# A different clock-raising preamble on TensorE, and one tile of a projection moved up on two engines

**Profile.** One profiled execution on the slowest core, in us unless ns is written; L12 is line 12 of the kernel. 1 busy time (PEld: TensorE's weight loads), 2 busy tenths in 40 slices (PEclk: granted clock), 3 DMA queues, 4 the chain that ended last, 5 costly groups with the idle time before them and its releaser, 6 DMA issues.

```text
span 1444.3 us, 19589 instructions
## 1 busy us (share of the span) xinstructions
PE 1402.5 (97%) x7273; PEld 1178.0 (82%) x7273; DVE 1047.5 (73%) x2087; ACT 715.2 (50%) x1124; POOL 46.5 (3%) x45
## 2 busy tenths in 40 slices
PE   7999999999899999999999999999999999999995
PEld 7998899999787777778777778777778777778774
DVE  4799998899637776667776667786667776544666
ACT  4988677877543444433444443343444333443322
POOL 0000000000000000000000000000000000000000
PEclk9999999999999999999999999999999999999998
DMA  6022111111233223333423232433224252001222
GB/s 218 30 88 74 59 60 59 60 45 59 93 83 88 58 67 74 98 105 96 125 58 75 72 109 61 144 95 81 71 76 117 59 146 59 14 17 30 59 56 62
DMA packets 110271, 111.94 MB, mean 78 GB/s; under 512 B 35936, under 2 KB 98144, under 8 KB 108256
## 3 DMA queue, kind: packets, MB, share of 16 engines
q1 hardware_dynamic: 109248, 109.88, 26.9%
q10 hardware_dynamic: 928, 0.79, 0.3%
HBM read 55.06 MB, written 31.46 MB: 60 GB/s over the span
## 4 chain that ended last, share of the span: by engine, by line
PE 86%; DVE 9%; issue 2%; ACT 2%; POOL 0%; POOLq 0%; DVEq 0%; ACTq 0%
PE upper L1140 28%; PE lower L1122 25%; PE lower L1140 18%; PE upper L396 7%; PE upper L353 3%; PE lower L363 2%; DVE logits L615 2%; DVE logits L609 2%; DVE pT_lo L603 1%; ACT logits L485 1%; PE lower L447 1%; PE lower L374 1%; ACT pT_hi L501 0%; PE upper L334 0%; DVE adjT_hi L592 0%
## 5 line engine op out<-in xcount | busy, mean ns | idle before, releaser
L1122 PE MATMUL lower<-adjT_hi,state_hi 128*128 128x512 f32 x768 | 302.8, 394 | 1.7 <-issue 1.7
L1122 PE MATMUL lower<-adjT_hi,state_lo 128*128 128x512 f32 x768 | 302.6, 394 | 0.0
L1415 DVE SCALAR_TENSOR_TENSOR reset<-reset,adj_rows 128x512 f32<-128x512 f32 x96 | 66.4, 691 | 168.7 <-ACT reset L1277 168.7
L1122 PEld LDWEIGHTS lower<-adjT_hi,state_hi 128*128 128x128 f32 x768 | 143.7, 187 | 37.5 <-issue 2.0
L1122 PEld LDWEIGHTS lower<-adjT_hi,state_lo 128*128 128x128 f32 x768 | 143.7, 187 | 35.4
L1241 ACT ACTIVATE aT_hi<-lower 128x512 fp32r<-128x512 f32 x96 | 57.2, 596 | 210.5 <-PE lower L1122 210.5
L1140 PE MATMUL upper<-aT_lo,gate_hi 128*128 128x512 f32 x384 | 151.8, 395 | 0.0
L1140 PE MATMUL upper<-aT_hi,gate_hi 128*128 128x512 f32 x384 | 151.7, 395 | 0.0
L1140 PE MATMUL upper<-aT_hi,gate_lo 128*128 128x512 f32 x384 | 151.7, 395 | 0.0
L1296 ACT ACTIVATE cand<-lower,bias 128x512 f32<-128x512 f32 x96 | 66.1, 688 | 137.8 <-DVE adj_rows L1434 103.6
L1267 ACT ACTIVATE adj_rows<-upper,bias 128x512 f32<-128x512 f32 x96 | 66.1, 688 | 133.2 <-PE upper L1140 130.3
(11 more groups left out here) (147 smaller groups left out, 3190.6 us busy)
## 6 DMA issues: line engine op xcount, KB each, us to landing
state_rows<-late_rows SPq DMA_DIRECT2D x256, 64.0 KB, 2.0
state_rows<-x_rows SPq DMA_DIRECT2D x8, 1024.0 KB, 7.0
adj_rows<-x_turned_rows SPq DMA_DIRECT2D x64, 128.0 KB, 3.4
x_in<-in_x_dram SPq DMA_DIRECT2D x7, 1024.0 KB, 5.6
x_rows<-x_rows SPq DMA_DIRECT2D x7, 1024.0 KB, 6.0
adj_rows<-late_rows SPq DMA_DIRECT2D x112, 64.0 KB, 2.0
out_dram<-x_rows SPq DMA_DIRECT2D x7, 1024.0 KB, 4.4
mixed_rows<-mixed SPq DMA_DIRECT2D x12, 512.0 KB, 2.6
```

The lines of the kernel that those rows point to most:

```text
L1122: last = nc.tensor.matmul(lower[q][:, :], w, m, start=(i == 0), stop=(i == len(prods) - 1))
L1415: nc.vector.scalar_tensor_tensor(out=reset[:, o, :], in0=reset[:, o, :], scalar=1.0, in1=hT[s][:, o, half(c)], op0=ALU.add, op1=ALU.mult). ...
```

**Starting point.**

| | before |
|---|---|
| time, median of 3 runs | 1447.65 us (1446.12 to 1447.82) |
| profiled execution, its own time | 1446.13 us |
| its span | 1444.3 us |
| TensorE busy in the span | 1402.5 us (97%) |
| VectorE, ScalarE busy | 1047.5 us, 715.2 us |
| mean granted TensorE clock | 0.993 |
| share of TensorE in the chain that ended last | 86% |
| TensorE busy from 20 to 25 us, granted clock | 1.71 us, 0.90 |
| TensorE busy from 25 to 30 us, granted clock | 4.24 us, 0.50 |
| TensorE busy from 40 to 80 us | 40.0 us |
| TensorE busy from 400 to 1444 us | 1029.3 us |
| first two low-part subtractions on VectorE (batch 0) | begin at 13.07 and 13.93 us, 0.69 us each |
| last weight column on VectorE | ends at 9.53 us |
| one score on ScalarE, 128x1024 | 1.15 us |
| one exponential on ScalarE, 128x1024 | 1.14 us |
| one copy of an h tile's high part | 0.36 to 0.38 us |

**Computes.**

```python
h = einsum('bnc,cf->bnf', x, W)
s1, s2 = einsum('bnf,f->bn', h, a1), einsum('bnf,f->bn', h, a2)
e = leaky_relu(s1[:, :, None] + s2[:, None, :], 0.2) * mask
att = softmax(e, axis=2)
y = elu(einsum('bij,bjf->bif', att, h) + beta * h)
x = layernorm(x + y)
...
x = layernorm(x + gated_steps(x, adj))     # three steps, 8 batches
```

**Change tried.** The preamble on TensorE has 20 products of 512 columns (the identity read four times through a broadcast view) in place of 44 of 128 columns. On ScalarE the copy of use 7 (the second h tile) stands ahead of the score of tile 0 instead of behind it. On VectorE the low part of use 7 stands ahead of the leaky ReLU and the mask of tile 0 instead of behind them.

```diff
-    WARM = 44
+    WARM = 20
...
         pe.wait_ge(minus_ready, 1)
+        wide_ident = minus_ident[:, :].rearrange("p (o m) -> p o m", o=1).to_broadcast([P, PER_BANK, P])
         for _ in range(WARM):
-            nc.tensor.matmul(shared.lower[3][:, 0:P], minus_ident[:, :], minus_ident[:, :], start=True, stop=True)
+            nc.tensor.matmul(shared.lower[3][:, :], minus_ident[:, :], wide_ident, start=True, stop=True)
...
         nc.scalar.activation(W_hi[:, :, :], W_ext[:, :, :], ACT.Copy).then_inc(W_hi_ready, 1)
-        for r in range(2, 7):
+        for r in range(2, 8):
             prep(0, 0, r)
         score(0, 0, 0)
-        prep(0, 0, 7)
         score(0, 0, 1)
...
         prep(0, 0, 6)
+        prep(0, 0, 7)
         leaky_relu(0, 0, 0)
         mask(0, 0, 0)
-        prep(0, 0, 7)
         prep(0, 0, 8)
```

**Outcome.** New time over old: 0.9965, so close to no change.

The kernel became faster. The ratio of the new time to the old is 0.9965 with a 95% interval of 0.9956 to 0.9974, which is 0.26% to 0.44% less. The medians are 1443.11 us (8 runs, 1441.29 to 1444.35) against 1446.88 us (8 runs, 1445.86 to 1449.35), 3.8 us less.

A forecast was written before the change was run, and what follows sets the result against it. The prediction took TensorE to bound the kernel from 40 us on, and before that a single chain of batch 0. Gains of 3.2 + 1.0 = 4.2 us gave 1443.4 us, range 1441.0 to 1446.0.

The forecast's parts named there:

- TensorE bounds the kernel from 40 us on: TensorE busy without a gap from 40 to 80 us, so what the first 40 us gain should reach the end nearly whole.
- the first part: Wider, shorter preamble on TensorE before x: s2 products start near 12.8 instead of 16.04 us, some 3.2 us earlier.
- the first half of x lands at 7.9 us and the chain then hangs on the second half: Start of batch 0: halves of x land about 7.9 and 10.3 us into the span; the later one sets the chain.
- the dense stream raises the clock midway: In the preamble, 20 products of 512 columns raise TensorE's clock partway, ending near 8.5 us; without the rise, 10.5 us.
- the second part: Second h tile's low part moved up: first transposition of probabilities gains about 1.4 us, about 1.0 surviving the low clock.
- The sum, 4.2 us: Whole kernel: 3.2 us from the earlier s2 products plus 1.0 us from the moved second h tile, giving 1443.4 us.
- The strongest way to a slower end: Preamble ends before x arrives, clock falls; transpositions and 18 s2 products at 1.2 GHz cost 4 us more than saved, 1449 us.

**Why the prediction came out as it did.**

**The main cause.** TensorE no longer works on its preamble after x has landed. Before, 44 products of 128 columns held it until 11.54 us; TensorE could begin on the first half of x at 9.10 to 9.19 us, as three profiles show in which it waited for the transfer (9.10 with the wide preamble alone, 9.19 in the second of two profiles of the changed kernel, 9.10 with no preamble). The cleanest test differs only in the number of narrow products, with the second h tile moved up in both: with 33 in place of 44 the preamble ends at 9.20 us, every later place is 2.0 us earlier, and the time is 1442.15 us in place of 1444.29. With the wide preamble alone, and the old place of the second h tile, the s2 products start at 13.13 us in place of 16.04, and the time is 1444.84 us against 1447.83 (ratio 0.9981, 0.9972 to 0.9990).

The second cause is independent: with the new place of the second h tile alone the time is 1444.29 us (ratio 0.9979, 0.9970 to 0.9988). The gains at the second transposition of probabilities are 2.55 us (wide preamble) and 1.80 us (order), and their sum, 4.35, is what the whole change has there (4.13 and 4.36 in two profiles). The fastest executions of that series come near to it too, 2.48 and 1.97 us against 4.09. The medians do not add up, 2.99 and 3.54 us against 3.74. They also hold falls of the clock that come in some executions and not in others (below); that these make the difference is likely and not shown.

**That TensorE bounds the kernel from 40 us on, so that the start is carried to the end: right.** In the first profile of the changed kernel a lead of 2.80 us at 38 us was 2.6 at the end; with the new order alone 1.81 us were 1.8.

**That the first part is worth 3.2 us: right in kind, 0.3 too large.** The s2 products came 2.87 us earlier. The prediction had them near 12.8 us; they began at 13.17.

**That the first half of x lands at 7.9 us and the chain then hangs on the second half: this step failed.** The 6.6 us behind the 7.9 belong to another transfer, the load for batch 1 issued at 14.5 us; the view of x_in in the kernel before, to 40 us, holds this issue beside the two of the earlier trace rows:

```profile
L242 SPq DMA_DIRECT2D x_in<-in_x_dram x1: 379/379/379, 14.5 to 14.5; - x1
```

Alone in its window it has 6.6 us to its landing, and the two halves have 7.6 and 8.5, so that the first landed near 8.9. The time of the second half, 10.3, was right (TensorE began on it at 10.44), but it did not set the start of the s2 products. VectorE in the changed kernel:

```profile
10.46 1.29 DVE L592 TENSOR_TENSOR adjT_hi<-upper,adjT_hi 128x512 fp32r<-128x512 f32 x2 [1.22 <-ACT adjT_hi L471]
...
11.66 0.69 DVE L811 TENSOR_TENSOR W_lo<-mixed,W_hi 128x516 fp32r<-128x516 f32 x1
12.27 1.28 DVE L592 TENSOR_TENSOR adjT_hi<-lower,adjT_hi 128x512 fp32r<-128x512 f32 x2
```

From the low parts of the first half on VectorE works without a gap, over the low part of the weights, to those of the second half. The high parts of the second half were there before its turn came. In the second profile of the same kernel the chain that ended last begins with the transfer of the first half (start, length):

```profile
1.25 7.89 DMA x_in<-in_x_dram
```

and it goes on through the sequence above. That the forecast start of the s2 products was nevertheless near is in part luck.

**That the dense stream raises the clock midway: right. It is worth less than the earlier end.** In four profiles 20 wide products took 6.16 to 7.44 us, where all slow would be about 8.5. The prediction had their end at 8.5 us, and it came between 8.1 and 9.4. It also held that without this rise the preamble would end at 10.5 us and the gain be 2 to 3 us; no run has a preamble that ends there. What the runs separate is the end of the preamble and the clock behind it. With 33 narrow products, which end at 9.2 us and leave the transpositions of x slow, the s2 products came 0.87 us later than in the first profile of the changed kernel, and the third transposition of probabilities 0.55 us later than in the second (37.01 against 36.46), but the time was 1442.15 us. With no preamble it was 1442.80 us. The whole change took 1443.11 and 1444.09 us in its two series. The three intervals of the ratio overlap (0.9957 to 0.9979, 0.9956 to 0.9980, 0.9956 to 0.9974), and each leaves about 1.5 us to either side. So the medians show no gain from the faster clock, and one of the 0.55 us seen in the profiles would be too small for them. With no preamble the profiled execution, one of the slower ones (1444.11 us), was 2.45 us behind the changed kernel's first profile at the first transposition of probabilities, and 1.9 us behind the 33 narrow products at the end of its span; four of the seven executions of that kernel took 1441.92 to 1442.80 us and so did not pay this.

The Trainium skill, "TensorE: Matmul & The Clock Gate", section "Part 1: The HAM clock gate", says that the moment at which the products turn fast differs from run to run of one kernel. The trace agrees: by an estimate from the lengths 6.16 and 7.44 us, with 0.43 us for a slow and 0.23 us for a fast product (start to start of the products of 512 columns at the head of the gated network, at 1.2 and at 2.4 GHz), about 8 and 14 of the 20 were slow.

**That the second part is worth 1.0 us: mis-sized, it is 1.8.** I took 1.4 us at the first transposition of probabilities and subtracted 0.4 for a clock that stays low. It was 1.81 us with the new order alone, and 1.80 were still there one tile later. TensorE began on the h tile for which it waited only 0.2 us later than before in that run (25.59 against 25.36 us), and had the products of just one h tile ahead of the transposition where there had been those of two with a wait between. The transposition itself still ran slowly (1.91 us in both), but the granted clock was back earlier (0.75 on average from 28 to 30 us, 0.50 before), and nothing was lost by the second transposition.

**The sum, 4.2 us, met the measured 3.8 with errors against each other, which is in part luck.** The terms were in truth larger together: 4.13 and 4.36 us at the second transposition, and 4.6 us between the fastest runs (1445.86 and 1441.29). The prediction put at nothing the falls of the clock that come later. The first profile of the changed kernel lost 1.33 us at 34.5 us (3.49 us for 18 products in place of 2.16), the second 2.8 us at 389 us (17.95 us for 64 products in place of 15.19), and neither fall was in the other profile. The times fit this: seven of the first eight of the changed kernel lie near 1441.4 us (mean granted clock 0.994) or between 1443.0 and 1443.5 (0.992 to 0.993), and seven of the eight of the kernel before near 1446.0 and 1447.7. That every slower group comes from such a fall is not shown.

**The strongest way to a slower end** had the clock fall in the gap between preamble and x. In no profile did it: with the wide preamble alone TensorE stood 1.03 us there, the longest such gap, and the 8 transpositions behind took 1.09 us, the fast pace. A fall soon behind was seen once, in the changed kernel with 7 additional products ahead of 33.8 us, where the s2 products ran slow from 13.1 us on, behind a wait of 1.56 us. It moved the first transposition of probabilities from 24.0 to 25.6 us, less than half of the 4 us that I had set, and that kernel was still faster than before.

**What stays open.** Whether a given gap of TensorE leads to a fall of the clock. Filling the 1.8 us before 33.8 us gave a profile without a fall there and a median of 1442.98 us, but one of two profiles without the filling had none either. Whether the wide preamble makes later falls more likely is open as well: the version with 33 narrow products had none of the later ones in its single profile. And whether a preamble is worth anything here is open below the 1.5 us or so that the intervals leave.

**What to carry to other kernels.**

A preamble that raises the clock must not outlast the wait that it hides: see when the first operand lands, not only when the first real product starts, since an overlong preamble leaves no idle time in the profile that would tell of it. Before such a preamble is tuned, run the kernel with none; here its median was as low. In a hand-written pipeline start, look for the copy that stands behind a long operation and for which two engines wait; moving it ahead costs the length of the copy and gave 1.8 us.

**What the runs showed of the hardware.**

The granted clock in the records reads 1.00 from the first microsecond of every profile, yet 44 products of 128 columns with their weight loads took 0.219 us each and 8 transpositions 1.74 us, where 0.87 is the pace later. Until the first recorded fall, only durations tell the level. The Trainium skill warns in "TensorE: Matmul & The Clock Gate", section "Seeing it yourself", that such clock events in a trace have been seen to be unreliable. This trace agrees by the durations above.

The 44 narrow products did not raise the clock in the 9.62 us that they took, and the transpositions behind them began at the slow pace too; the 20 wide ones turned fast before their end, which came after 6.16 to 7.44 us.

In each of the eight profiles the granted clock fell to 0.50 during the 2.8 to 3.5 us in which TensorE waited for an h tile of batch 0, or within 2 us after them. Shorter waits were not decided by the program: the clock fell to 0.50 behind a wait of 1.80 us in one execution and did not behind 1.81 us in another of the same program, and the same holds for the 1.7 us before the first product of the gated network, where it cost 2.8 us of 1442.
